# Loading message rows and node rows one quad further ahead instead of two, in a software-pipelined graph network kernel

### What is the reference?

```python
h = jnp.maximum(_layernorm(x), 0.0)
# layer 0 (edge filter from 50 Gaussians of the edge weight)
m = (h @ W_lin.T)[src] * (shifted_softplus(basis @ Wf1 + bf1) @ Wf2 + bf2)
agg = segment_sum(m, dst, num_segments=N_NODES)
x = x + shifted_softplus(agg @ Wm1 + bm1) @ Wm2 + bm2
# layer 1 (row = src, col = dst: mean over the edges of each src)
h = jnp.maximum(_layernorm(x), 0.0)
neigh = h[dst] @ W_neigh.T + b_neigh
count = jnp.clip(segment_sum(ones, src), 1.0, None)[:, None]
x = x + h @ W_self.T + b_self + segment_sum(neigh, src) / count
```

### What does the change do?

`AHEAD` is 1, not 2, and the stages behind it move up: the node stage by one step (its message windows are loaded in step s for quad s - 6, not s - 7, and all behind it likewise), the neighbour stage by two (its hidden rows for quad s - 12, not s - 14). `LAG` becomes 14, so the main phase has 112 steps in place of 114. Buffers that alternate by quad parity swap `even` and `odd` where a distance moved by one. The order of the parts within a step is the same on each engine. The quads whose self part stays in SBUF are the same (from 61 on); eight steps are written out around that point, not four, and 16 at the start, not 20. The diff of VectorE, ScalarE and TensorE shows one pattern and is cut.

```diff
-AHEAD = 2
-LAG = 16
+AHEAD = 1
+LAG = 14
...
-KEEP_AT = 72
-KEPT_FROM = KEEP_AT - 11
+KEPT_FROM = 61
+KEEP_AT = KEPT_FROM + 7
...
-    for s in range(KEEP_AT, KEEP_AT + 4):
+    for s in range(KEEP_AT, KEEP_AT + 8):
         peeled(s)
-    rounds(KEEP_AT + 4, until, True)
+    rounds(KEEP_AT + 8, until, True)
...
                     def load_windows(j, par):
 
                         for p in range(2):
-                            up_to = j + AHEAD if p == par else j + AHEAD - 1
+                            up_to = j + AHEAD if p != par else j + AHEAD - 1
...
                     def load_hidden(q, par):
 
                         for p in range(2):
-                            up_to = q + AHEAD if p == par else q + AHEAD - 1
+                            up_to = q + AHEAD if p != par else q + AHEAD - 1
...
                     def step(s, even, odd, pair, slot, late):
-                        if there(s - 9):
-                            load_x(s - 9, odd)
-                        if there(s - 12) and not kept(s - 12, late):
-                            store_y(s - 12, even)
+                        if there(s - 8):
+                            load_x(s - 8, even)
+                        if there(s - 11) and not kept(s - 11, late):
+                            store_y(s - 11, odd)
                         if even == 0 and there(s):
                             load_ew(pair)
-                        if there(s - 7):
-                            load_windows(s - 7, odd)
-                        if there(s - 13):
-                            load_keys(s - 13, odd)
-                        if there(s - 14):
-                            load_hidden(s - 14, even)
+                        if there(s - 6):
+                            load_windows(s - 6, even)
+                        if there(s - 11):
+                            load_keys(s - 11, odd)
+                        if there(s - 12):
+                            load_hidden(s - 12, even)
                         if there(s - 3):
                             store_msg(s - 3, odd)
-                        if there(s - 11):
-                            store_h1(s - 11, odd)
+                        if there(s - 10):
+                            store_h1(s - 10, even)
...
-                        if there(s - 16):
-                            scatter(s - 16, even)
+                        if there(s - 14):
+                            scatter(s - 14, even)
...
-                        if there(s - 8):
-                            one_hots(s - 8, even)
-                        if there(s - 15):
-                            edge_hots(s - 15, odd)
-                        if there(s - 16):
-                            hidden_out(s - 16, even)
+                        if there(s - 7):
+                            one_hots(s - 7, odd)
+                        if there(s - 13):
+                            edge_hots(s - 13, odd)
+                        if there(s - 14):
+                            hidden_out(s - 14, even)
                         if there(s - 3):
                             message(s - 3, odd)
...
-                        if there(s - 15):
-                            if there(s - 8):
-                                pe.wait_ge(n_aggT, s - 8 + 1)
-                            edge_rows(s - 15, odd)
+                        if there(s - 13):
+                            if there(s - 7):
+                                pe.wait_ge(n_aggT, s - 7 + 1)
+                            edge_rows(s - 13, odd)
```

More of the change, by code:

```diff
@@ L945, in step @@
                     def step(s, even, odd, pair, slot, late):
-                        if there(s - 8):
-                            one_hots(s - 8, even)
-                        if there(s - 15):
-                            edge_hots(s - 15, odd)
-                        if there(s - 16):
-                            hidden_out(s - 16, even)
+                        if there(s - 7):
[4 more added lines that the diff above has]
+                            hidden_out(s - 14, even)
                         if there(s - 3):
                             message(s - 3, odd)
-                        if there(s - 10):
-                            square_root(s - 10, nroot, nsquare, n_root, n_square)
+                        if there(s - 9):
+                            square_root(s - 9, nroot, nsquare, n_root, n_square)
                         if there(s - 1):
                             square_root(s - 1, root[:], square[:], e_root, e_square)
-                        if there(s - 10):
-                            times_var(s - 10, nmv, nsquare, nratio, n_square, n_ratio)
+                        if there(s - 9):
+                            times_var(s - 9, nmv, nsquare, nratio, n_square, n_ratio)
                         if there(s - 2):
@@ L963, in step @@
                             times_var(s - 1, emv[:, odd, :, :], square[:], ratio[:], e_square, e_ratio)
+                        if there(s - 8):
+                            soften(s - 8, nu_ps[:], bm1_low, nlu[:], nsu[:], n_softln, n_mlp, n_soft)
                         if there(s - 9):
-                            soften(s - 9, nu_ps[:], bm1_low, nlu[:], nsu[:], n_softln, n_mlp, n_soft)
-                        if there(s - 10):
-                            correction(s - 10, nratio, nfactor, n_ratio, n_factor)
+                            correction(s - 9, nratio, nfactor, n_ratio, n_factor)
                         if there(s - 1):
                             correction(s - 1, ratio[:], factor[:], e_ratio, e_factor)
-                        if there(s - 11):
-                            node_out(s - 11, odd, late)
-                        if there(s - 15):
-                            row_keys(s - 15, odd)
+                        if there(s - 10):
+                            node_out(s - 10, even, late)
+                        if there(s - 13):
+                            row_keys(s - 13, odd)
                         if there(s - 1):
                             inverse_root(s - 1, factor[:], root[:], rstd[:], e_factor, e_norm, e_rstd)
[L976 to L981, removed]
+                        if there(s - 9):
+                            inverse_root(s - 9, nfactor, nroot, nrstd, n_factor, None, n_rstd)
+                        if there(s - 6):
+                            window_dst(s - 6, even)
+                        if there(s - 9):
+                            node_norm(s - 9, odd)
                         if there(s - 1):
@@ L984, in step @@
                             soften(s - 1, u_ps[:], bf1_low, ln_out[:], su[:], e_softln, e_filter, e_soft)
-                        if there(s - 9):
-                            residual(s - 9, odd)
+                        if there(s - 8):
+                            residual(s - 8, even)
                         if there(s):
@@ L991, in step @@
                                 take_src(s + 2, even)
-                        if there(s - 9):
-                            dve.wait_ge(n_x1, s - 9 + 1)
-                            row_stats(x1[:, odd, :, :], nstats, n_stats)
+                        if there(s - 8):
+                            dve.wait_ge(n_x1, s - 8 + 1)
+                            row_stats(x1[:, even, :, :], nstats, n_stats)
                         if there(s):
@@ L997, in step @@
                             row_aggr(s, stats, emv[:, even, :, :], e_stats, e_aggr)
-                        if there(s - 9):
-                            wait_used(dve, n_ln, s - 9, 1)
-                            row_aggr(s - 9, nstats, nmv, n_stats, n_aggr)
+                        if there(s - 8):
+                            wait_used(dve, n_ln, s - 8, 1)
+                            row_aggr(s - 8, nstats, nmv, n_stats, n_aggr)
                     nc.vector.memset(row_out[:], 1.0).then_inc(x_ones, 1)
@@ L1057, in step @@
                     def step(s, even, odd, pair, slot, late):
-                        if there(s - 9):
-                            evacuate(s - 9, by_half(aggs[:]), tiles_ps(agg_at), n_agg, n_u, n_aggT)
+                        if there(s - 8):
+                            evacuate(s - 8, by_half(aggs[:]), tiles_ps(agg_at), n_agg, n_u, n_aggT)
                         if there(s - 3):
@@ L1066, in step @@
                             norm_relu(xg[:, even, :, :], rstd, shift, xn, e_norm)
[L1067 to L1072, removed]
+                        if there(s - 14):
+                            evacuate(s - 14, by_half(ehT), tiles_ps(rows_at), x_sum, n_neigh, x_rows, ACT.Relu)
+                        if there(s - 8):
+                            clamp(s - 8, nu_ps[:], bm1_top, nclamp[:], n_u, n_clamp)
+                        if there(s - 10):
+                            evacuate(s - 10, nhT[:], turn_ps[:], n_turned, n_self, n_hT, ACT.Relu)
                         if there(s - 1):
                             log_var(s - 1, emv[:, odd, :, :], lnv[:], e_aggr, e_ln)
```

(61 more changed lines are left out.)

### What does the profiler show before the change?

The page is one execution under the profiler, slowest core; times in us unless marked ns, Lnnn a source line. Parts: engine busy times, 40 slices in busy tenths (PEclk is TensorE's granted clock), DMA queues, the critical chain, the costliest instruction groups (busy, mean ns, idle before and its releaser), DMA issues. The chain is left out here.

```text
span 1713.6 us, 52472 instructions
## 1 busy us (share of the span) xinstructions
PE 1546.1 (90%) x14618; PEld 1206.4 (70%) x14618; DVE 1412.7 (82%) x4723; ACT 1136.2 (66%) x2695; POOL 1083.7 (63%) x943
## 2 busy tenths in 40 slices
PE   3678679999999999999999999999999874899997
PEld 1344446777777777777777777777787664888886
DVE  8999458988888888888888888988888743888886
ACT  6957678877777777777777787777775411444443
POOL 6930543666666766666666667677674353777776
PEclk9889699999999999999999999999999987999999
DMA  3000255776777777777777777767766645999997
GB/s 95 0 1 7 74 140 168 221 223 205 228 216 226 215 221 226 214 225 217 215 218 221 223 216 196 207 201 199 205 196 184 175 123 143 275 280 280 280 278 213
DMA packets 281447, 327.75 MB, mean 191 GB/s; under 512 B 42557, under 2 KB 208959, under 8 KB 281349
## 3 DMA queue, kind: packets, MB, share of 16 engines
q1 hardware_dynamic: 204356, 248.84, 49.6%
q0 software_dynamic: 25248, 52.08, 10.7%
q10 hardware_dynamic: 51744, 25.70, 5.2%
HBM read 206.74 MB, written 119.72 MB: 191 GB/s over the span
## 5 line engine op out<-in xcount | busy, mean ns | idle before, releaser
L803 POOL DMA_INDIRECT xg<-in_x,srcs x392 | 413.1, 1054 | 347.3 <-issue 221.6
L814 POOL DMA_INDIRECT row_table<-row_out,posq x392 | 385.2, 983 | 169.9 <-issue 114.1
L1301 PE MATMUL psum<-bin_rows,bin_hot 64*128 64x129 f32 x3920 | 246.8, 278 | 44.2 <-DVE bin_hot L1273 43.0
L1301 PEld LDWEIGHTS psum<-bin_rows,bin_hot 64*128 64x128 f32 x3920 | 229.1, 189 | 61.9 <-DVE bin_hot L1273 47.5
L1054 ACT ACTIVATE nhT<-psum 128x512 f32<-128x512 f32 x98 | 58.6, 597 | 166.5 <-PE psum L1113 160.8
L1141 PE MATMUL psum<-hotT,hwin 64*128 64x128 f32 x2352 | 162.1, 285 | 6.4 <-issue 3.9
L1048 ACT ACTIVATE xn<-xg,shift,rstd 128x128 f32<-128x128 f32 x392 | 161.0, 491 | 6.0 <-DVE shift L868 5.7
L1129 PE MATMUL psum<-hot,win 64*128 64x128 f32 x2352 | 157.7, 280 | 4.2 <-DVE hot L898 4.1
L1141 PEld LDWEIGHTS psum<-hotT,hwin 64*128 64x128 f32 x2352 | 144.1, 192 | 19.5 <-issue 10.2
L1273 DVE TENSOR_TENSOR bin_hot<-iota,bin_rel 128x1280 f32<-128x1280 f32 x98 | 148.2, 1512 | 4.3
L1129 PEld LDWEIGHTS psum<-hot,win 64*128 64x128 f32 x2352 | 138.9, 187 | 16.4 <-DVE hot L898 5.1
(11 more groups left out here) (167 smaller groups left out, 3522.5 us busy)
## 6 DMA issues: line engine op xcount, KB each, us to landing
win<-msg_table SPq DMA_DIRECT2D x392, 96.8 KB
hwin<-h_table SPq DMA_DIRECT2D x392, 96.0 KB
bin_rows<-row_table SPq DMA_DIRECT2D x196, 162.5 KB, 3.6
msg_table<-msgw SPq DMA_DIRECT2D x98, 258.0 KB
nx<-in_x_nodes SPq DMA_DIRECT2D x98, 256.0 KB
h_table<-h1s SPq DMA_DIRECT2D x98, 256.0 KB
y_table<-ys SPq DMA_DIRECT2D x61, 256.0 KB
out<-xg ACTq DMA_DIRECT2D x50, 256.0 KB, 3.7
```

What stands on the lines that cost most here:

```text
L803: nc.gpsimd.indirect_dma_start(out=xg[:, par, t, :], out_offset=None, in_=ins["x"], in_offset=bass.IndirectOffsetOnAxis(ap=srcs[:, par, t: ...
L814: nc.gpsimd.indirect_dma_start(out=row_dram, out_offset=bass.IndirectOffsetOnAxis(ap=posq[:, par, t:t + 1], axis=0), in_=row_out[:, par, t ...
L1301: last = nc.tensor.matmul(bank[2 * slot + b][:, h * MW:(h + 1) * MW], bin_hot[half_at(b), slot % 2, w, h * P:(h + 1) * P], bin_rows[half_a ...
```

### What were the times without the change?

| what | value |
|---|---|
| time, median of 3 (lowest, highest) | 1721.08 us (1717.33, 1721.67) |
| profiled execution, its own time | 1716.76 us |
| its span | 1713.6 us |
| TensorE matmul busy | 1546.1 us (90%) |
| TensorE weight loads (overlapping) | 1206.4 us (70%) |
| VectorE busy | 1412.7 us (82%) |
| ScalarE busy | 1136.2 us (66%) |
| GpSimd busy | 1083.7 us (63%) |
| data moved by DMA | 327.75 MB, mean 191 GB/s |

### Faster or slower?

Run time stayed within half a per cent, up by 0.42%.

The kernel after takes 1727.30 us (median of 11, 1723.53 to 1732.45), the kernel before 1720.04 us (median of 11, 1715.83 to 1726.17). The ratio is 1.0042, 95% interval 1.0026 to 1.0057: slower by some 7 us, where 8 us less had been forecast. The profiled execution of the kernel after took 1726.11 us, its span is 1722.5 us.

The account below looks back on a forecast made before the run. TensorE was taken to set the pace between fill and drain. Two filling and two draining steps fewer save 31.8 us, two more full steps cost 23.7 us: 8 to 9 us gained, 1712 us, range 1705 to 1719.

Parts of the forecast that it names:

- the gain from two steps fewer: Main phase, 114 to 112 steps: idle TensorE time in fill and drain falls, 8 to 9 us gained in all.
- two filling steps: Start of the main phase: 15 filling steps become 13, at 8.5 us each.
- two draining steps: End of the main phase: 16 draining steps become 14, at 7.4 us each.
- two full steps: Middle of the main phase: 83 full steps become 85, costing 23.7 us more.
- the closer stages cost nothing: Full steps: loads still name the same earlier stores, only distances between parts shrink, so the step stays at an estimated 11.85 us.
- longer waits for message windows: VectorE window loads: waits cost TensorE 0.25 us in each of 85 full steps, 21 us lost, 1733 us; slower: 0.06.
- total work, transfers and the full step should stay as they are: Main phase: only distances between edge, node and neighbour parts shrink, nothing is taken from TensorE's full step, estimated at 11.85 us.
- the chance of 0.06 for slower: Whole kernel: chance given to a slower time, beside 0.72 for faster and 0.22 for no change.

### Why was the prediction wrong?

**The main cause.** The change also moved VectorE's code. In the kernel after, the second loop of the main phase lies so that each jump back finds its first code gone: VectorE stands still for 3.4 to 4.1 us, five packets of instructions are fetched per round, and TensorE, which sets the pace, loses 5 us at each of four jumps. At the first of them it waits 3.45 us for VectorE, and the slower work behind the wait, at a granted clock of 0.50 at first, takes another 1.66 us. With 40 idle semaphore increments added at VectorE's start, which move the code and leave the schedule as it is, the changed kernel took 1705.71 us instead of 1727.30 us (before: 1719.55 us in the same series). With four written-out steps in the middle instead of eight, and nothing added, it took 1708.32 us. That is about 20 us lost to the refetches against 11 to 14 us gained by the change. The same 40 increments took the kernel before, without the change, from 1719.55 to 1749.61 us, with the same gaps. TensorE's granted clock averages 0.84 to 0.91 in the four long steps and 1.00 in most steps between them (0.94 and 0.98 in two that follow a long one).

**Right: the gain from two steps fewer.** It was forecast that two filling steps (17 us) and two draining steps (14.8 us) go and two full steps (23.7 us) come, 8 to 9 us in all. From the starts in the timelines, without the refetches, the fill went from 130.4 to 112.9 us, the full steps from 990.6 us (83) to 1013.9 us (85), the drain to its last expansion from 113.7 to 99.0 us: 17.5 + 14.7 - 23.3 = 8.9 us. These are from one trace of each kernel. Over all executions the median span of the recorded instructions fell by 10.8 us (40 increments added) and 8.4 us (four written-out steps), the median time by 13.8 and 11.2 us; what shortens the time outside the span by some 3 us is not shown.

**Right: the closer stages cost nothing.** The forecast was that the order of stores and loads leaves the full step alone. With the refetches gone a full step takes 11.93 us on average in both schedules. The rival that the forecast named, longer waits for message windows, did not come: they were 24.8 us in the kernel after and 24.5 us with the 40 increments, against 27.9 us before, each in 700 us.

**Wrong: "total work, transfers and the full step should stay as they are".** This step failed. It counted the instructions that the engines execute and took where they lie for indifferent. The diff showed the mover in plain sight, 16 written-out steps at the start for 20 and eight in the middle for four, and it was told as bookkeeping. In the kernel after the full step averages 12.16 us, 20 us more over 85 steps. The range, 1705 to 1719 us, holds the time of the changed schedule without the fault; the chance of 0.06 for slower was too small, as it priced one mechanism and no other.

**Not the written-out steps themselves.** Eight of them in the middle of the kernel before, in place of four, changed nothing (1717.75 us against 1719.77), and with VectorE's second loop wholly written out the changed kernel took 1710.78 us: straight code was fetched ahead of its use, without a gap.

**A page on it.** The Trainium skill, Runtime: NRT & Kernel Launch, section Instruction fetch mechanics, says that an engine fetches code in sequence and that a taken branch to code no longer held forces a fetch before execution goes on. The traces agree in that: 3.4 to 4.1 us of idle VectorE after the jump, none in straight code. The page gives blocks of 16 KiB; here VectorE's packets are of 8,192 bytes and the fault comes back, with five packets per round, when 128 increments are added instead of 40 (1735.80 us), so the measurement decides.

**Still open.** Whether the two halves of the change, the node stage closer and the neighbour stage closer, add up: alone, with 20 and 60 increments added against refetches, they took 1708.91 and 1709.38 us (0.60% and 0.66% less than before), together, without the refetches, 1705.71 us (40 increments added) and 1708.32 us (four written-out steps in the middle).

### What carries over to other kernels?

A diff that writes out other steps, or shortens a prologue, also moves every later loop: look at the instruction queue between a loop's jumps, and for idle time put down to issue ahead of its first instruction that returns once a round, before the schedule is blamed. Here a loop whose code was fetched anew at every jump was put right by moving it 40 instructions (1705.71 us), by another number of written-out steps ahead of it (1708.32 us), or by writing it out (1710.78 us). Steps taken out of fill and drain are worth their idle time alone: each gives back its length, less that of a full step for every two.

### What was not expected of the hardware?

The same loop of 278 or 279 VectorE instructions cost nothing at 13 of the places measured and 20 to 83 us at two others (20 and 30 us where it is jumped back to four times, 83 us where twelve times), by its place alone. Three instructions further on, a jump cost 7 us instead of 5: VectorE had a second gap, of 1.2 to 1.7 us in the loop with four jumps. Added instructions that only increment a semaphore aren't free: 128 of them took about 12 us on VectorE, and the first statistics of the main phase came 4.85 us later than in the kernel before.
